# A gated cross-attention and expert kernel on 8 cores: transfers issued at once, row scores in 64-row pairs, low weight parts on GpSimd, and a new order of steps

**Profile.** The page is one execution under the profiler, slowest core; times in us unless marked ns, Lnnn a source line. Parts: engine busy times, 40 slices in busy tenths (PEclk is TensorE's granted clock), DMA queues, the critical chain, the costliest instruction groups (busy, mean ns, idle before and its releaser), DMA issues.

```text
span 62.7 us, 1443 instructions; the slowest of 8 cores (59.6 to 62.7 us)
## 1 busy us (share of the span) xinstructions
PE 49.0 (78%) x538; PEld 36.9 (59%) x538; DVE 43.7 (70%) x137; ACT 25.8 (41%) x61; POOL 19.5 (31%) x47
## 2 busy tenths in 40 slices
PE   5999706979998999999989999999999634704200
PEld 1335506967664765766769979999998411501000
...
DMA packets 1592, 3.42 MB, mean 55 GB/s; under 512 B 177, under 2 KB 1330, under 8 KB 1330
## 3 DMA queue, kind: packets, MB, share of 16 engines
...
q10 hardware_dynamic: 288, 0.35, 2.1%
...
HBM read 3.20 MB, written 0.13 MB: 53 GB/s over the span
## 4 chain that ended last, share of the span: by engine, by line
PE 52%; DVE 21%; DMA 13%; issue 4%; ACT 2%; POOL 2%; SPq 1%; DVEq 0%
PE ps L1003 10%; PE ps L939 8%; DMA mask_sb<-mask 7%; DMA ctxw_sb<-w_ctx 6%; PE ps L907 4%; PE ps L873 4%; PE ps L874 3%; PE ps L1031 3%; PE ps L912 3%; DVE kdiag L627 2%; PE ps L985 2%; PE ps L987 2%; PE ps L986 2%; POOL rstd L354 2%; DVE inv_sum L675 2%
## 5 line engine op out<-in xcount | busy, mean ns | idle before, releaser
L354 POOL TENSOR_TENSOR rstd<-var_e,half_neg 128x1 f32<-128x1 f32 (+1 forms) x7 | 4.1, 582 | 27.8 <-DVE var_e L593 27.8
L1003 PE MATMUL ps<-w_sb,h_sb 128*128 128x128 f32 x64 | 8.9, 296 | 0.0
L1003 PEld LDWEIGHTS ps<-w_sb,h_sb 128*128 128x128 f32 x64 | 8.1, 204 | 0.2
L519 ACT ACTIVATE probs<-ps 128x512 f32<-128x512 f32 x10 | 5.7, 597 | 6.0 <-PE ps L912 4.6
L656 DVE TENSOR_REDUCE neg_max<-ps 128x4 f16<-128x616 f32 x8 | 6.3, 804 | 1.7 <-PE ps L874 1.7
L544 ACT ACTIVATE h_sb<-ps 128x512 f32<-128x512 f32 x8 | 4.7, 597 | 5.9 <-PE ps L987 5.9
L725 DVE SCALAR_TENSOR_TENSOR acc<-ps,wx,acc 128x128 f32<-128x128 f32 x14 | 4.9, 349 | 1.9 <-PE ps L1003 1.5
L1052 PE MATMUL ps<-const-float32-0.0 128*128 128x512 bf16 x14 | 5.4, 567 | 0.8 <-PEq L1128 0.8
L987 PE MATMUL ps<-xn_hi,w_lo 128*128 128x128 f16 x32 | 5.9, 224 | 0.0
L985 PE MATMUL ps<-xn_hi,w_hi 128*128 128x128 f16 x32 | 5.9, 224 | 0.0
L986 PE MATMUL ps<-xn_lo,w_hi 128*128 128x128 f16 x32 | 5.9, 224 | 0.0
...
## 6 DMA issues: line engine op xcount, KB each, us to landing
w_sb<-w SPq DMA_DIRECT2D x2, 1024.0 KB, 9.1
...
ctxw_sb<-w_ctx SPq DMA_DIRECT2D x1, 193.0 KB, 3.6
...
```

The source lines that it names most:

```text
L354: nc.gpsimd.tensor_tensor(rstd[:, n, t], var_e[:, n, t], half_neg[:, t], ALU.pow).then_inc(rstd_ready[s], 1)
L519: nc.scalar.activation(probs[:, s, u, :], bank(SCB + n % 2), ACT.Exp).then_inc(probs_ready, 1)
L1003: last = nc.tensor.matmul(ps[:, DOWNB[v % 2], D * (e % 2):D * (e % 2) + D], h_sb[:, s, 2 * e + c, :], w2_sb[:, 2 * e + c, :], start=(c == ...
```

**Old kernel.**

| | us |
|---|---|
| device time, median of 3 runs | 65.19 (64.11 to 65.19) |
| device time of the profiled run | 64.69 |
| span of its slowest core, core 6, first to last instruction | 62.7 |
| spans of its 8 cores | 59.6 to 62.7 |

**Computes.**

```python
x = x + tanh(g_xattn[0]) * L0_xattn(layernorm(x), ctx, ctx, mask, Wq, Wk, Wv, Wu, bu)   # 16 heads of 8
x = x + tanh(g_ffn[0])   * L0_ffn(layernorm(x), Wg, W1, W2)      # 8 experts of 128x256, top 2 by softmax gate
x = x + tanh(g_xattn[1]) * L1_xattn(layernorm(x), ctx, ...)      # K_hat = cos(K Wr + br); softmax(Q K_hat) V
x = x + tanh(g_ffn[1])   * L1_ffn(layernorm(x), kernel, scales, bias)
# L1_ffn: x in bf16; x_q = (x / s_in) as float8_e4m3fn, k_q likewise; y = x_q @ k_q * (s_in * s_k), as bf16, + bias
```

**Change tried.**

- SyncE no longer waits for x and mask; the w_rows load is gone, and bv1 travels in w_rest (128 columns more, 512 bytes a row).
- `row_scores` multiplies 64 rows of `qst` by 64 rows of `kdiag`, once for each half, and then adds the two bias matmuls.
- `w_lo` moves from VectorE to GpSimd as a subtraction; ScalarE writes a second, scaled fp32 copy of w1 for it (`w1_s`).
- `v1` loses its two bias matmuls and moves behind the last exponential; ScalarE scales it by the gate, GpSimd adds the gated bias. The factor for the inverse sum (755) goes.
- `pick` has fewer and shorter steps: no cast, one instruction for both weights, one compare and one product for both picks.
- The over-range product and its matmul (1045) go; VectorE takes a maximum of |xb| for each row, and GpSimd turns it into a scale for the row (`s_row`).
- `y1` on VectorE is cut into `ys`, `yb`, `x4`, which are placed between steps of the other tile.
- All four orders are new.

```diff
-REST_COLS, REST_N = columns([("wu0", P), ("bu0", P), ("wq1", P), ("bq1", 1), ("wg", E_N), ("g", 4), ("s", 2)])
-ROW_COLS, ROW_N = columns([("bv1", P)])
+REST_COLS, REST_N = columns([("wu0", P), ("bu0", P), ("wq1", P), ("bq1", 1), ("wg", E_N), ("g", 4), ("s", 2), ("bv1", P)])
...
         ORDER = {
             "tensor": listed("""
-                warm:7:14 kx xn0_t kc q xn0_t:1 q:0:1 vx q:1 row z row:0:1 cen v1 max row:0:2 row:0:3 sc sc:0:1
-                row:1 av max:0:1 row:1:1 row:1:2 sc:0:2 av:0:1 row:1:3 max:1 sc:0:3 av:0:2 sc:0:4 sc:1 max:1:1
-                av:0:3 av:0:4 sc:1:1 sc:1:2 av:1 proj sc:1:3 av:1:1 sc:1:4 av:1:2 av:1:3 xn1_t av:1:4 gate up
-                up:0:1 wqk proj:1 down down:0:1 up:0:2 xn1_t:1 up:0:3 down:0:2 down:0:3 up:1 gate:1 up:1:1 x2_t
-                down:1 up:1:2 s1 up:1:3 down:1:1 down:1:2 down:1:3 p1_t o1 x2_t:1 s1:1 xq p1_t:1 o1:1 xq:1 y1
-                y1:1
+                warm:7:14 kx xn0_t vx xn0_t:1 q q:0:1 q:1 kc row cen row:0:1 z row:0:2 max row:0:3 sc sc:0:1
+                row:1 av max:0:1 row:1:1 row:1:2 sc:0:2 sc:0:3 max:1 av:0:1 row:1:3 sc:0:4 av:0:2 sc:1 max:1:1
+                sc:1:1 av:0:3 av:0:4 sc:1:2 av:1 sc:1:3 proj sc:1:4 av:1:1 av:1:2 v1 av:1:3 xn1_t av:1:4 wqk gate
+                up proj:1 up:0:1 up:0:2 down up:0:3 xn1_t:1 down:0:1 up:1 gate:1 down:0:2 down:0:3 up:1:1 up:1:2
+                x2_t down:1 s1 up:1:3 down:1:1 down:1:2 down:1:3 p1_t o1 x2_t:1 s1:1 xq p1_t:1 o1:1 y1 xq:1 y1:1
                 """),
             "vector": listed("""
-                norm0 mask xn0 k_rows q k_dve k_dve:0:1 k_dve:0:2 k_dve:0:3 q:0:1 row row:0:1 q:1 max row:0:2
-                row:0:3 row:1 max:0:1 row:1:1 w_lo row:1:2 row:1:3 max:1 w_lo:0:1 max:1:1 w_lo:0:2 attn scales
-                w_lo:0:3 proj norm1 xn1 xn1_t attn:1 gate pick proj:1 norm1:1 down xn1:1 down:0:1 w_fp8 xn1_t:1
-                down:0:2 down:0:3 gate:1 norm2 pick:1 down:1 s1 down:1:1 down:1:2 p1_t down:1:3 norm2:1 o1 norm3
-                s1:1 xn3 xq p1_t:1 o1:1 norm3:1 xn3:1 xq:1 y1 y1:1
+                norm0 mask xn0 k_rows k_dve:0:3 k_dve:0:2 k_dve q k_dve:0:1 q:0:1 row row:0:1 row:0:2 max q:1
+                row:0:3 row:1 max:0:1 row:1:1 max:1 row:1:2 row:1:3 scales max:1:1 w_fp8 attn proj norm1 xn1
+                xn1_t attn:1 gate proj:1 norm1:1 pick xn1:1 down xn1_t:1 down:0:1 gate:1 down:0:2 down:0:3 norm2
+                pick:1 down:1 s1 down:1:1 down:1:2 p1_t down:1:3 norm2:1 o1 norm3 s1:1 xn3 xq p1_t:1 o1:1 norm3:1
+                ys xn3:1 yb xq:1 x4 ys:1 yb:1 x4:1
                 """),
             "scalar": listed("""
-                wk wq xn0_t kx xn0_t:1 q kc idents q:0:1 w_up q:1 z gates cen vhi sc sc:0:1 w_up:0:1 sc:0:2
-                w_up:0:2 w_up:0:3 sc:0:3 sc:0:4 sc:1 sc:1:1 sc:1:2 sc:1:3 sc:1:4 xn1_t khat gate up up:0:1 up:0:2
-                xn1_t:1 up:0:3 up:1 gate:1 x2_t wqk up:1:1 up:1:2 up:1:3 s1 p1_t x2_t:1 s1:1 p1_t:1
+                wk wq kx xn0_t xn0_t:1 q idents vhi q:0:1 gates kc cen q:1 z w_up sc sc:0:1 w_up:0:1 w_up:0:2
+                sc:0:2 sc:0:3 sc:0:4 sc:1 sc:1:1 w_up:0:3 sc:1:2 sc:1:3 sc:1:4 khat xn1_t up v1 gate up:0:1
+                up:0:2 xn1_t:1 wqk up:0:3 up:1 gate:1 up:1:1 x2_t up:1:2 up:1:3 s1 p1_t x2_t:1 s1:1 p1_t:1
                 """),
             "gpsimd": listed("""
-                early sums norm0 w_gate bias centre x_bu bias:1 zred bias_r norm1 norm1:1 norm2 w_fp8 norm2:1
-                norm3 norm3:1 xq xq:1
+                early norm0 bias centre x_bu bias:1 sums zred bias_r w_lo w_lo:0:1 w_lo:0:2 w_lo:0:3 norm1 w_gate
+                norm1:1 w_fp8 v1 norm2 norm2:1 norm3 xq norm3:1 xq:1
                 """),
         }
...
             sp.dma_start(mask_sb[:, :, :].rearrange("p s t -> p (s t)"), mask[:, :]).then_inc(mask_in, 16)
-            sp.wait_ge(x_in, 16)
-            sp.wait_ge(mask_in, 16)
-            sp.dma_start(rows_sb[:, :], w_rows[:, :]).then_inc(rows_in, 16)
             sp.dma_start(ctxw_sb[:, :], w_ctx[:, :]).then_inc(ctxw_in, 16)
             sp.dma_start(rest_sb[:, :], w_rest[:, :]).then_inc(rest_in, 16)
             sp.dma_start(w1_sb[:, :], w1[:, :]).then_inc(w1_in, 16)
...
+            def low_up_weights(_, u):
+
+                pool.wait_ge(w1_step, u + 1)
+                c, f = slice(UF * u, UF * u + UF), slice(UF * P * u, UF * P * u + UF * P)
+                nc.gpsimd.tensor_tensor(w1_lo[:, c, :].rearrange("p c f -> p (c f)"), w1_s[:, f],
+                                        w1_hi[:, c, :].rearrange("p c f -> p (c f)"), ALU.subtract
+                                        ).then_inc(ffn_w_set, 1)
+
+            def value_bias(*_):
+                pool.wait_ge(gates_set, 1)
+                settled(nc.gpsimd.tensor_scalar(g_bv[:, :], w_r("bv1"), gates[:, 2:3], None, ALU.mult))
+                pool.wait_ge(v1_copied, 1)
+                nc.gpsimd.tensor_tensor(v1[0:TH, :, :], v1[0:TH, :, :],
+                                        g_bv[0:TH, :].unsqueeze(1).broadcast_to([TH, 2, D]), ALU.add
+                                        ).then_inc(v1_ready, 1)
...
+            def row_scale(s, _):
+
+                pool.wait_ge(peak_set[s], 1)
+                settled(nc.gpsimd.tensor_scalar(far[:, s, 0:1], peak[:, s:s + 1], s_inv[:, 0:1], OVER_A, ALU.mult, ALU.mult))
+                settled(nc.gpsimd.tensor_scalar(far[:, s, 1:2], far[:, s, 0:1], OVER_B, 0.0, ALU.mult, ALU.mult))
+                nc.gpsimd.tensor_tensor(s_row[:, s:s + 1], far[:, s, 1:2], s_prod[:, :], ALU.add).then_inc(over_ready[s], 1)
...
+            def second_values(*_):
+                act.wait_ge(v1_mm, 1)
+                act.wait_ge(gates_set, 1)
                 nc.scalar.activation(v1[0:TH, :, :],
-                                     ps[0:TH, VB, 2 * P:2 * P + 2 * D].rearrange("p (c d) -> p c d", d=D), ACT.Copy
-                                     ).then_inc(v_ready, 1)
+                                     ps[0:TH, VB, 2 * P:2 * P + 2 * D].rearrange("p (c d) -> p c d", d=D), ACT.Copy,
+                                     scale=gates[0:TH, 2:3]).then_inc(v1_copied, 1)
...
                 act.wait_ge(w1_in, 16)
                 f = slice(UF * P * u, UF * P * u + UF * P)
                 nc.scalar.activation(w1_hi[:, UF * u:UF * u + UF, :].rearrange("p c f -> p (c f)"), w1_sb[:, f],
-                                     ACT.Copy, scale=WS).then_inc(w1_step, 1)
+                                     ACT.Copy, scale=WS)
+                nc.scalar.activation(w1_s[:, f], w1_sb[:, f], ACT.Copy, scale=WS).then_inc(w1_step, 1)
...
             def expert_weights(s, _):
-                settled(nc.vector.max_index(top_i[:, s, :], top8[:, s, :], logits[:, s, :]))
-                settled(nc.vector.tensor_copy(top_f[:, s, :], top_i[:, s, 0:2]))
+                nc.vector.max_index(top_i[:, s, :], top8[:, s, :], logits[:, s, :])
                 dve.wait_ge(th_ready[s], 1)
                 dve.wait_ge(gates_set, 2)
-                nc.vector.tensor_scalar(gw[:, s, 0:1], th[:, s:s + 1], 1.0, half_gate[:, 0:1], ALU.add, ALU.mult)
-                settled(nc.vector.tensor_scalar(gw[:, s, 1:2], th[:, s:s + 1], 1.0, half_gate[:, 1:2],
-                                                ALU.subtract, ALU.mult))
-                for k in range(2):
-                    last = nc.vector.tensor_scalar(pick[:, s, k, :], cst("iota"), top_f[:, s, k:k + 1],
-                                                   gw[:, s, k:k + 1], ALU.is_equal, ALU.mult)
-                settled(last)
-                settled(nc.vector.tensor_tensor(wx[:, s, :], pick[:, s, 0, :], pick[:, s, 1, :], ALU.add))
+                settled(nc.vector.scalar_tensor_tensor(out=gw[:, s, :], in0=half_gate[:, 2:4], scalar=th[:, s:s + 1],
+                                                       in1=half_gate[:, 0:2], op0=ALU.mult, op1=ALU.add))
+                settled(nc.vector.tensor_tensor(pick[:, s, :, :], cst("iota").unsqueeze(1).broadcast_to([P, 2, E_N]),
+                                                top_i[:, s, 0:2].unsqueeze(2).broadcast_to([P, 2, E_N]), ALU.is_equal))
+                settled(nc.vector.tensor_tensor(picked[:, s, :, :], pick[:, s, :, :],
+                                                gw[:, s, :].unsqueeze(2).broadcast_to([P, 2, E_N]), ALU.mult))
+                settled(nc.vector.tensor_tensor(wx[:, s, :], picked[:, s, 0, :], picked[:, s, 1, :], ALU.add))
...
             def scale3(s, _):
                 dve.wait_ge(rstd_ready[s], 4 if s == 0 else 3)
                 scale(3, s, x3[:, s, :], xb[:, s, :], rstd[:, 3, s:s + 1])
+                dve.wait_ge(xn_ready[s], 3)
+                nc.vector.tensor_reduce(peak[:, s:s + 1], xb[:, s, :], X, ALU.max, apply_absolute_value=True
+                                        ).then_inc(peak_set[s], 1)
...
-            def y1(s, _):
+            def unscale(s, _):
                 dve.wait_ge(y1_mm[s], 1)
```

(38 more changed lines are left out.)

89 lines of the change are left out of this document (39 added, 50 removed).

**Forecast.** Bounds: a late w_ctx stalling TensorE at `kc`, then TensorE's full list, then a chain of short steps. -2.55 - 0.35 + 1.05 - 1.05 - 0.15 = -3.05 from 64.69 gives 61.6 us; range 59.6 to 63.8.

**Effect.** New time over old: 0.933, so faster.

The changed kernel takes 60.23 us in the median of six runs (60.05 to 60.63), beside 65.19 (64.11 to 65.83) for the kernel before in the same session; the ratio is 0.933, 95% interval 0.923 to 0.943. Its profiled execution took 60.31 us, with a span of 58.5, against 64.69 and 62.7. A program on all cores sometimes runs disturbed, at a lower granted clock on one die; such runs count in the medians and not in the ratios, and the profiled execution of before is one of them (cores 4 to 7 have a median clock of 0.903, cores 0 to 3 of 0.931).

What follows compares the result with a forecast made beforehand.

Steps and rivals of the forecast that it cites:

- A: Start to the first row maximum: w_ctx lands earlier and `kc`, now behind the queries, waits for nothing; -2.55 us.
- B: First row maximum to first `sc`: `v1` leaves TensorE's list and VectorE becomes the limit; -0.35 us.
- E: Tail behind the last `down`: `ys` and `x4` fill waits, `peak` and `yb` add 0.2; -0.15 us.
- main case: Whole kernel: the forecast holds without any rival, 60.8 to 62.6 us; remaining chance 0.45.
- free pairs: Rival, row scores: the 64-row pairs overlap at no cost, a unit 0.40, total 60.1 us; chance 0.20.
- other cores' weights slow mask: Rival at the start: mask lands 2.0 us later, less the cover +1.35, total 63.0 us; chance 0.12.
- slower than before: Rival at the start: weights served together with x, mask, w_first; mask 5 us late gives 66.5 us; chance 0.04.
- C: First `sc` to `xn1_t`: paired row units and the moved `v1` lengthen TensorE's full list; +1.05 us.
- row units: Within first `sc` to `xn1_t`: four row-score units at 0.65 instead of 0.53 us, +0.5.
- D: `xn1_t` to the last `down`: `wqk` ahead of `gate`, `proj:1` ahead of `pick`, 16.1 instead of 17.16 us; -1.05.
- a late GpSimd: Rival ahead of `xn1_t`: `w_lo` takes 2.55 us each, `norm1` waits 1.65, total 63.3 us; chance 0.12.
- ScalarE waiting for w1: Rival ahead of the first exponential: w1 lands as late as now, costs 1.4 us, total 63.0; chance 0.07.

Runs made afterwards that it cites:

- without the hold: The kernel before with only SyncE's two waits for x and mask taken away, all else as it was: 61.85 us, ratio to before 0.962.

**Why the prediction was right or wrong.**

The total was 1.3 us too high (61.6 against 60.31 of the profiled run): A gave 0.53 less than its step, and B to E together 1.7 more (the last 0.15 lies between span and time). The time lies below the 60.8 to 62.6 of the main case. It lies within 59.6 to 63.8 only because that range left room for free pairs (60.1), and free pairs are not what happened; that part was luck.

**A** was right in its mechanism on core 4: w_ctx lands at 7.33 (6.9 to 7.8 over the cores), w1 at 11.5 to 12.7, `kc` waits for nothing, and the maximum comes 5.8 after the keys' start (predicted 5.94, 6.01 to 11.95). The size was off by 0.53. The step took the keys' start "as now", 6.01; on core 4 it was 6.69, as the warm-ups ran at 0.44 each to the end, and over the cores of before it already lay between 5.12 and 6.60. And it gave the mask 0.65 of cover from 5.82. By mask plus 5.9 a mask read at 6.05 gives 11.95, which leaves 0.2. The rival "other cores' weights slow mask" came in small: the mask is read on average at 5.69 instead of 5.20 over the eight cores, but at 6.50 and 6.88 on cores 2 and 5, and there it sets A (12.41 and 12.79). The rival beyond it, slower than before, is also mis-added: by its own rule a mask 5 us late gives 65.95 and not 66.5.

**B** was mis-sized by 0.36. VectorE's three maxima and the shift do set it, but without the waits that I had added: three in 2.50, the shift done at 15.17, `sc` at 15.23. The step counts four row units on TensorE; three stand there. And it overlooked the second stall, w1 ahead of `q:1` on ScalarE, as I read core 6, where it tied. That doesn't change core 6's B, but it set the cores that were not last.

**C** failed in the term "row units", +0.5. The form of the new unit was right, an overlapped pair and two changes of depth, and its size nearly (0.61 for 0.65; a change costs 0.11 and not 0.15). But the old unit was priced at 0.53 everywhere, while the one behind `av` cost 0.65 already; measured +0.21. `v1` was right (0.59 for 0.6). And a gain was missing: without the hold C is 12.95 instead of 13.28 on every core, in the old order. About half of this is idle time and half busy time of TensorE (13.11 of 13.27 on core 6, 12.95 of 12.95 without the hold); which of the held transfers carries it is not shown. 13.28 - 0.33 + 0.59 + 0.21 is 13.75; the new order's own part would then be -0.2, for which I have no experiment. As the Trainium skill has it (TensorEngine Tiling (Array Packing), section Tiling Modes), a change of mode drains TensorE. The runs agree and put it at 0.11 a change (0.37 against 0.26 in either kernel), so that whether a pair unit pays depends on what stands before it.

**D** was right in its mechanism (the norm of tile 1 ahead of `pick`) and mis-sized in two terms that cancel in part: the work took 15.73 where I had 15.4, and I left 0.4 to 0.9 for a lower clock, which stayed at 1.00. On cores of before that were at full clock D was 16.37. So 0.64 is the change's own gain, and the other 0.79 on core 6 is clock that this run of before had lost. The place of `pick` alone carries 1.01, more than the whole 0.64; what takes the other 0.37 back no run tells.

**E** had its parts right and one missing. The interleave is worth 0.3 to 0.4, as predicted; `peak` took 0.29 for 0.28. On cores at full clock E fell from 11.79 to 11.11, 0.68, more than the 0.15 predicted. What is left beside the interleave I only read from the timelines: the second tile's steps `xb` and `fw` of VectorE, 0.43 and 0.38 long where GpSimd worked beside them on the overflow, are 0.35 and 0.29, and `r1g` is gone. No run tells these apart. On core 4 the tail then lost 0.77 to the clock against the cores at full clock; core 6 of before had lost 0.5 in the same way. That leaves -0.34 between the two.

Of the rivals, free pairs and a late GpSimd are refuted (0.61 a unit, 1.16 a part), as is ScalarE waiting for w1, which shows only where transfers are held again. The one on the far side, all transfers served as one, didn't occur.
